# Attention probabilities split by rows and turned by transposing DMAs, with a new order on every engine

**Trace summary.** One profiled execution on the slowest core, in us unless ns is written; L12 is line 12 of the kernel. 1 busy time (PEld: TensorE's weight loads), 2 busy tenths in 40 slices (PEclk: granted clock), 3 DMA queues, 4 the chain that ended last, 5 costly groups with the idle time before them and its releaser, 6 DMA issues.

```text
span 1013.1 us, 21178 instructions
## 1 busy us (share of the span) xinstructions
PE 894.1 (88%) x5376; PEld 521.0 (51%) x5376; DVE 847.8 (84%) x2222; ACT 653.4 (64%) x1141; POOL 393.6 (39%) x617
## 2 busy tenths in 40 slices
PE   0019999917999999999999999999999999999996
PEld 0019999903455555555555555555555555555542
DVE  7998999805888888888888888888888888888884
ACT  5716666624676767776676777776766777666652
POOL 1336666563333333333333333333333333333420
PEclk9999999957999999999999999999999999999998
DMA  1002222192344444333333444444444333333433
GB/s 37 0 13 61 66 66 65 41 132 55 83 112 111 114 115 109 104 104 104 104 104 104 114 114 112 119 121 114 114 114 114 104 104 104 104 104 104 108 100 104
DMA packets 237168, 95.52 MB, mean 94 GB/s; under 512 B 215393, under 2 KB 224993, under 8 KB 237153
## 3 DMA queue, kind: packets, MB, share of 16 engines
q1 hardware_dynamic: 227664, 92.20, 34.3%
q0 software_dynamic: 9488, 3.15, 2.9%
HBM read 15.09 MB, written 16.78 MB: 31 GB/s over the span
## 4 chain that ended last, share of the span: by engine, by line
PE 74%; POOL 2%; DVE 2%; issue 1%; ACT 1%; DMA 1%; POOLq 0%; DVEq 0%; SPq 0%; ACTq 0%
PE bank L827 21%; PE bank L838 11%; PE bank L64 8%; PE bank L756 6%; PE bank L801 6%; PE bank L757 5%; PE bank L802 5%; PE bank L758 5%; PE bank L803 5%; PE bank L813 1%; POOL up L686 1%; DVE hidden L1043 0%; DVE p_lo L1010 0%; DMA hidden_t<-hidden 0%; DMA yt<-y 0%
## 5 line engine op out<-in xcount | busy, mean ns | idle before, releaser
L827 PE MATMUL bank<-up,yt 128*128 128x512 bf16 x1024 | 236.7, 379 | 2.3 <-DMA yt<-y 1.5
L518 PE MATMUL mix<-p,q 128*128 128x128 f32 x512 | 103.1, 283 | 78.5 <-DVE q L475 78.5
L699 POOL TENSOR_SCALAR scale<-moments 128x1 f32<-128x1 f32 x128 | 28.3, 221 | 335.3 <-DVE moments L984 335.0
L827 PEld LDWEIGHTS bank<-up,yt 128*128 128x128 f16 x1024 | 100.0, 98 | 109.5 <-DMA yt<-y 1.9
L1043 DVE SCALAR_TENSOR_TENSOR hidden<-bank,gates,silu 128x128 bf16<-128x128 f32 x512 | 143.6, 343 | 9.6 <-ACT silu L893 9.5
L888 ACT ACTIVATE p_hi<-bank 128x512 f16<-128x512 f32 x128 | 69.6, 595 | 111.3 <-PE bank L64 111.3
L997 DVE TENSOR_REDUCE neg_max<-bank 128x1 f32<-128x512 f32 x128 | 88.2, 689 | 60.9 <-PE bank L758 60.9
L838 PE MATMUL bank<-down,hidden_t 128*128 128x512 bf16 x512 | 121.9, 381 | 3.6 <-DMA hidden_t<-hidden 2.0
L518 PEld LDWEIGHTS mix<-p,q 128*128 128x128 f32 x512 | 78.7, 194 | 83.8 <-issue 83.8
L756 PE MATMUL bank<-x_hi 128*128 128x512 f16 x256 | 98.4, 384 | 23.5 <-POOL x_lo L713 21.5
L905 ACT ACTIVATE x_hi<-bank,shift,scale 128x512 f16<-128x512 f32 x64 | 49.5, 773 | 83.8 <-POOL shift L704 83.8
(11 more groups left out here) (147 smaller groups left out, 1761.8 us busy)
## 6 DMA issues: line engine op xcount, KB each, us to landing
out<-h_t SPq DMA_DIRECT2D x64, 256.0 KB, 2.1
h<-h_t SPq DMA_DIRECT2D x31, 512.0 KB, 3.2
c<-in_c SPq DMA_DIRECT2D x128, 64.0 KB, 2.2
up<-in_w POOLq DMA_DIRECT2D x16, 128.0 KB, 4.4
down<-in_w POOLq DMA_DIRECT2D x1, 1024.0 KB, 11.0
yt<-y SPq DMA_TRANSPOSE x64, 2.7
hidden_t<-hidden SPq DMA_TRANSPOSE x64, 2.7
xt_lo<-x_lo SPq DMA_TRANSPOSE x32, 2.8
```

The source lines that it names most:

```text
L518: last = nc.tensor.matmul(PS[2 * p + s][:, h * P:(h + 1) * P], W[term][s][:, h, :, :].rearrange("p a1 a0 -> p (a1 a0)"), W["p"][p][:, :, s ...
L827: last = mm(F[2 * half + w][:], W["yt"][:, c, 0, k, :], W["up"][:, k, half, w, :], start=(k == 0), stop=(k == LC - 1))
```

**Starting point.**

- time, median of 3 runs: 1016.69 us (1015.14 to 1017.28)
- time of the profiled execution; its span: 1015.29 us; 1013.1 us
- TensorE busy (matmul): 894.1 us, 88%
- VectorE busy: 847.8 us, 84%
- ScalarE busy: 653.4 us, 64%
- GpSimd busy: 393.6 us, 39%
- chain that ended last: PE 74% of the span
- hardware DMA queue: 227664 packets, 34.3% of 16 engines

**Reference program.**

```python
# x: (32, 256, 64, 2); h, result: (32, 256, 512), f32
h = tok(x, log_dt, log_w_real, w_imag, 512)      # K = 2 Re sum_n C (exp(dtA)-1)/w exp(dtA l)
def attn(x):                                      # x = layernorm(h), per batch 256 x 512
    scores  = einsum('bci,bcj->bij', x, x)        # 512 x 512 per batch
    weights = softmax(scores, axis=-1)
    return einsum('bij,bcj->bci', weights, x)     # context: sum over j
h = h + attn(layernorm(h))
def ffn(x, router_w, w1, w2, w3):                 # 8 experts, top 2, 256 tokens of 512 per batch
    top, selected = top_k(x @ router_w.T, 2); top = softmax(top)
    # in bf16: routed = (silu(x w1[e]) * (x w3[e])) @ w2[e], weighted by top, summed over the two
h = h + ffn(layernorm(h))
```

**Modification.** The row of probabilities stays unturned until it is split. ScalarE makes the high f16 part from the f32 exponentials in SBUF, with the inverse of the row sum as its scale; VectorE makes the low part in one instruction (multiply by the inverse, subtract the high part). Both parts of 128 rows lie side by side in `p_parts`, and one transposing DMA (128 rows, 1024 columns of f16) writes them to `p_t`, four a batch. The TensorE transposes, the VectorE division, and two identity matrices go. The router's sums move from the output bank to bank `A[2]`, the banks of scores and context are dealt out anew, and TensorE, ScalarE, VectorE, GpSimd and the DMA queue each have a new order, in which the router of a batch opens the next step.

```diff
+                def turn_parts(b, i):                                  # SyncE's queue
+                    if not first(b):
+                        sp.wait_ge(context_ready, HC * b)
+                        sp.sem_inc(sp_held, 1)
+                    sp.wait_ge(p_lo_ready, LC * b + i + 1)
+                    sp.sem_inc(sp_held, 1)
+                    sp.dma_start_transpose(W["p_t"][:, i, :, :, :].rearrange("j n k t -> j (n k) t"),
+                                           W["p_parts"][:, PART_SLOT[i], :, :].rearrange("t n l -> t (n l)"))\
+                        .then_inc(parts_turned[i], DMA)
...
-                def turn_probs(b, i):                                  # TensorE
...
-                    for j in range(LC):
-                        last = transpose(nc, A[TURN_BANK[i]][:, j * P:(j + 1) * P], W["probs"][:, i, j * P:(j + 1) * P],
-                                         ident, start=(j == 0), stop=(j == LC - 1))
-                    last.then_inc(probs_turned, 1)
...
                 def probs_hi(b, i):                                    # ScalarE
-                    act.wait_ge(probs_turned, LC * b + TURN_PLACE[i])
-                    S.activation(W["p_hi"][:, :, i * P:(i + 1) * P],
-                                 A[TURN_BANK[i]][:].rearrange("j (k i) -> j k i", k=LC), ACT.Copy).then_inc(p_hi_ready, 1)
+                    act.wait_ge(inverse_ready, LC * b + i + 1)
...
+                    if i == 2:
+                        act.wait_ge(parts_turned[0], DMA * b + DMA)
+                    if i == 3:
+                        act.wait_ge(parts_turned[1], DMA * b + DMA)
+                    S.activation(W["p_parts"][:, PART_SLOT[i], 0, :], W["probs"][:, EXP_SLOT[i], :], ACT.Copy,
+                                 scale=W["row_inv"][:, i:i + 1]).then_inc(p_hi_ready, 1)
...
-                def divide(b, i):                                      # VectorE
-                    dve.wait_ge(exp_ready, LC * b + EXP_PLACE[i])
-                    V.reciprocal(W["row_inv"][:, i:i + 1], W["row_sum"][:, i:i + 1]).then_inc(att_chain, 1)
-                    dve.wait_ge(att_chain, LC * b + DIVIDE_PLACE[i])
-                    V.tensor_scalar(W["probs"][:, i, :], W["probs"][:, i, :], W["row_inv"][:, i:i + 1], None, ALU.mult)\
-                        .then_inc(probs_ready, 1)
+                def inverse(b, i):
+                    dve.wait_ge(exp_ready, LC * b + i + 1)
+                    V.reciprocal(W["row_inv"][:, i:i + 1], W["row_sum"][:, i:i + 1]).then_inc(inverse_ready, 1)

                 def probs_lo(b, i):
-                    dve.wait_ge(p_hi_ready, LC * b + HI_PLACE[i])
-                    cols = slice(i * P, (i + 1) * P)
-                    V.tensor_tensor(W["p_lo"][:, :, cols], A[TURN_BANK[i]][:].rearrange("j (k i) -> j k i", k=LC),
-                                    W["p_hi"][:, :, cols], ALU.subtract).then_inc(p_lo_ready, 1)
+                    dve.wait_ge(p_hi_ready, LC * b + i + 1)
+                    V.scalar_tensor_tensor(out=W["p_parts"][:, PART_SLOT[i], 1, :], in0=W["probs"][:, EXP_SLOT[i], :],
+                                           scalar=W["row_inv"][:, i:i + 1], in1=W["p_parts"][:, PART_SLOT[i], 0, :],
+                                           op0=ALU.mult, op1=ALU.subtract).then_inc(p_lo_ready, 1)
```

More of the change, by code:

```diff
@@ L295, in _ @@
             S.activation(T["sh"][:], T["rad"][:], ACT.Sin, scale=0.5).then_inc(sines_ready, 1)
-            act.wait_ge(consts_set, 8)
+            act.wait_ge(consts_set, 6)
             for some in LO_HALVES:
@@ L540, in tower @@
     A, F, O_BANK = (PS[0], PS[1], PS[6]), PS[2:6], PS[7]
-    SCORE_BANK, TURN_BANK, H_BANK, CONTEXT_BANK = (0, 2, 1, 2), (0, 1, 2, 1), (0, 2), (0, 1)
-    SCORE_PLACE, MAX_PLACE, EXP_PLACE = (2, 1, 3, 4), (2, 1, 3, 4), (2, 1, 3, 4)
-    DIVIDE_PLACE, TURN_PLACE, HI_PLACE, LO_PLACE = (2, 1, 3, 4), (1, 2, 3, 4), (1, 2, 3, 4), (1, 2, 4, 3)
+    SCORE_BANK, H_BANK, CONTEXT_BANK = (0, 1, 1, 2), (0, 1), (2, 0)
+    EXP_SLOT, PART_SLOT = (0, 1, 2, 0), (0, 1, 0, 1)
+    R_BANK = A[2]
     weights_here = sem("weights_here")
@@ L549, in tower @@
     x_turned = sem("x_turned")
+    h_kept = sem("h_kept")
     moments_ready = [sem("x_moments_ready"), sem("y_moments_ready")]
@@ L562, in tower @@
     exp_ready = sem("exp_ready")
-    probs_ready = sem("probs_ready")
-    probs_turned = sem("probs_turned")
+    inverse_ready = sem("inverse_ready")
+    parts_turned = [sem(f"parts_turned{i}") for i in range(LC)]
     p_hi_ready = sem("p_hi_ready")
@@ L599, in final, with late @@
         return isinstance(b, int) and b == B - 1
+    def late(b, n):
+        return isinstance(b, int) and b >= B - n
     def run(engine, step):
@@ L657, in load_h @@
                             .then_inc(h_here, DMA)
+                if t is not None:
+                    turn_x(t, 1)
                 if a is not None:
                     load_h(a)
+                if t is not None:
+                    turn_x(t, 0)
+                if v is not None:
+                    turn_gated(v, 0)
                 if u is not None:
                     turn_y(u, 0)
+                if t is not None:
+                    turn_parts(t, 0)
+                    turn_parts(t, 1)
                 if v is not None:
@@ L667, in step @@
                 if t is not None:
[L668 to L671, removed]
+                    turn_parts(t, 2)
+                    turn_parts(t, 3)
                 if v is not None:
@@ L717, in low @@
                         pool.dma_start(W["down"][:], D["w2"].rearrange("e f d -> f e d")).then_inc(weights_here, DMA)
+                if v is not None:
+                    low(1, v, 1)
                 if t is not None:
                     norm(t, 0, 1)
+                    low(0, t, 0)
+                    low(0, t, 1)
                 if u is not None:
                     norm(u, 1, 0)
-                if t is not None:
-                    low(0, t, 1)
-                if u is not None:
+                    low(1, u, 0)
                     norm(u, 1, 1)
-                    low(1, u, 0)
-                    low(1, u, 1)
                 if a is not None:
                     norm(a, 0, 0)
-                    low(0, a, 0)
             run(pool, step)
@@ L743, in scores @@
                     pe.wait_ge(x_lo_ready, HC * b + HC)
-                    if i == 0 and not first(b):
-                        pe.wait_ge(h2_ready, HC * b - 1)
[L746 to L752, removed]
@@ L753, in scores @@
-                    bank = A[SCORE_BANK[i]][:]
+                    if i == 0:
+                        pe.wait_ge(h_kept, HC * b + 2)
+                    if i == 1:
+                        pe.wait_ge(h_kept, HC * b + 1)
+                    if i == 2:
+                        pe.wait_ge(exp_ready, LC * b + 2)
+                    if i == 3 and not early(b, 1):
+                        pe.wait_ge(h2_ready, HC * b - 1)
+                    rows, cols = slice(i * P, (i + 1) * P), slice(0, L)
+                    bank = A[SCORE_BANK[i]][:, cols]
@@ L754, in scores @@
                     for c in range(HC):
                         hi, lo = W["x_hi"][:, c, :], W["x_lo"][:, c, :]
-                        mm(bank, hi[:, rows], hi, start=(c == 0), stop=False)
-                        mm(bank, hi[:, rows], lo, start=False, stop=False)
-                        last = mm(bank, lo[:, rows], hi, start=False, stop=(c == HC - 1))
+                        mm(bank, hi[:, rows], hi[:, cols], start=(c == 0), stop=False)
+                        mm(bank, hi[:, rows], lo[:, cols], start=False, stop=False)
@@ L759, in scores @@
+                        last = mm(bank, lo[:, rows], hi[:, cols], start=False, stop=(c == HC - 1))
                     last.then_inc(scores_ready, 1)
-                def turn_probs(b, i):
[L762 to L770, removed]
-                    for j in range(LC):
-                        last = transpose(nc, A[TURN_BANK[i]][:, j * P:(j + 1) * P], W["probs"][:, i, j * P:(j + 1) * P],
-                                         ident, start=(j == 0), stop=(j == LC - 1))
-                    last.then_inc(probs_turned, 1)
@@ L779, in turn_h @@
                     h = T["h_t"][:, 0, :, :] if first(b) else W["h"][:]
[L780 to L783, removed]
+                    if c == 0 and not early(b, 2):
+                        pe.wait_ge(h2_ready, HC * b - 2)
+                    if c == 1 and not early(b, 1):
+                        pe.wait_ge(exp_ready, LC * b - 1)
                     for m in range(M):
@@ L790, in context @@
                     if c == 0:
-                        pe.wait_ge(p_lo_ready, LC * b + LC)
+                        for i in range(LC):
+                            pe.wait_ge(parts_turned[i], DMA * b + DMA)
                         for n in range(2):
                             pe.wait_ge(xt_here[n], DMA * b + DMA)
[L794 to L798, removed]
+                    if c == 0 and not early(b, 1):
```

(149 more changed lines are left out.)

47 lines of the change are left out of this document (5 added, 42 removed).

**Estimate beforehand.** TensorE, without idle time, was taken as the bound: 2.1 us a step freed less 0.7 us of waits is 1.4 us, times 32 is 46 us, so about 971 us, with a range from 947 to 1003.

**Effect.** Change in run time: +1.4%.

The changed kernel takes 1030.14 us, median of 4 runs (1028.96 to 1031.52), beside 1016.57 us of the kernel before (4 runs as well): a ratio of 1.0135, 95% interval 1.0122 to 1.0147. It is 1.35% slower, where 971 us was forecast. The profiled execution took 1028.96 us.

A forecast was written before the change was run, and what follows sets the result against it.

The forecast's parts named there:

- TensorE bounds, so 2.1 us of a step of 24.1 come free, and 22.0 us are left: Tower steps: TensorE has no idle time; removing 16 f32 transposes saves 2.1 us a step, 68 us over 32 batches.
- TensorE will wait about 0.7 us a step: TensorE in the tower: new waits of about 0.7 us a step, leaving 1.4 us of the 2.1 us gained.
- ScalarE's two extra table loads take part of the gain: ScalarE: alternating Exp and Silu four times a step adds two 1.283 us loads, making about 19.5 us of a 22.0 us step.
- Ten transposes a step keep the DMA engines under 0.65 busy: DMA engines: six a step and the copies keep them 0.40 busy; four more, 2.7 us to landing, stay under about 0.65.
- The low part costs what it did, and VectorE falls to 19.3 us a step: VectorE: losing the division saves 1.9 us a step; the low part stays about 0.684 us; busy falls from 21.2 to 19.3.
- The way to a slower kernel that was named: ScalarE's order: waits of about 7 us, less 1.9, on 19.5 us give a 24.6 us step, about 1033 us; chance slower 0.11.

**Why the prediction was wrong.**

**The main cause.** The change removes 16 transposes a step from TensorE, and the step does not become shorter (23.78 us before, 23.75 after), because the new order closes a loop through SyncE's in-order queue that is itself 23.6 to 23.8 us long. Before the change hidden's second half stood ahead of x's transposes in this queue. Now the transposes of x stand first and wait for the context of the batch ahead; behind them stand the copy of h, hidden's first half, y and the first two of the new transposes; behind those the transpose of hidden's second half, whose landing releases the down matmuls; and behind these TensorE runs router, two scores and the context. In the turn of 23.63 us the queue's seven issues take 10.2 us, the last transpose from its issue to its landing 2.75 us, TensorE's part 10.6 us. The two new transposes alone hold the queue for 2.95 us of that (two times 1.23 us and the gaps). With one copy (0.51 us, of h) moved ahead of x's transposes and nothing else changed, the queue's part fell to 9.2 us, the step to 23.22 us and the kernel from 1030.1 to 1006.9 us, the gain in the first steps included. The same move ended TensorE's own wait for that copy, 0.35 us a step; no run separates the two, but TensorE's wait for hidden came after that one, and hidden waited for the queue alone.

**Why it is slower and not equal.** With the middle of the tower level, the ends decide. The first router came 7.4 us later, the steps next to the ends cost 4.9 us more (1.9 and 3.0), and after the last router it took 2.6 us more; the middle gave back 0.8 us. The filling, up to the first router, is the same queue: the copy of h for the second batch stood behind a transpose of x, landed 9.64 us after its issue among the loads of the weights, and held up TensorE. With that copy first in the queue the first router came at 262.4 us instead of 269.2 (261.8 before the change). The emptying is another matter. Nearly all of the 3.0 us of the last five steps are in the last one (24.1 us for 21.0). Behind the last router the order of SyncE's queue is not on the chain any more, only the landing of one transpose: TensorE stood without work for 4.9 us, and the granted clock was 0.58 in the mean of the next 8 us (1.2 GHz for most of them), so that sixteen expert matmuls took 6.48 us, for 3.6 us in the tower. No run separated these parts.

**Step by step.**
- "TensorE bounds, so 2.1 us of a step of 24.1 come free, and 22.0 us are left": half right. TensorE was the bound before. Both sizes were a little too large, and the errors cancel: the step was 23.78 us (27 table loads in 650 us counted it too coarsely), and the busy time of the transposes overlaps the matmuls behind them. On the chain of the kernel before, which goes on with the next matmul's start, the 16 transposes of a step take 0.87 and 0.92 us.

```profile
946.70 0.87 PE bank L64 x8
...
950.13 0.92 PE bank L64 x8
```

  That is 1.8 us, and TensorE's own work would be a step of about 22.0 us, an estimate from 23.78 less 1.8.
- "TensorE will wait about 0.7 us a step": this is the term that failed. It lost about 23.75 - 22.0 = 1.8 us, all that was freed. The profile counts 1.0 us a step of that as idle; most of the rest is that matmuls start 0.22 us apart but are counted as 0.38 us long, so that each of some four waits a step costs up to 0.16 us more than its idle time. The term was guessed from ScalarE's load, the small number of slots and x's parts, and no loop was followed round: of 12.9 us idle in 300, 6.3 were for hidden's landings and 4.4 for h's, and only 1.9 lay ahead of the scores, which need x's parts. The sum had a slip besides, 1.4 times 32 is 45 and not 46 us, which changes nothing.
- "ScalarE's two extra table loads take part of the gain": they came (four a step for two, 1283 ns each), but they are not the cause. With Silu replaced by a copy, and so no load at all, the kernel still took 1021.0 us and its chain was the same loop, at 23.43 us a step.
- "Ten transposes a step keep the DMA engines under 0.65 busy": right, 0.61, and the new transposes landed in 2.8 us, for 2.7 us of y's before. What was not counted is that one queue issues them all, 1.23 us each, in a fixed order; a busy share of the engines says nothing of that.
- "The low part costs what it did, and VectorE falls to 19.3 us a step": the first is wrong, 957 ns in the mean for 684, or 1.1 us a step more; but it is not on the loop. At most it lengthened x's low part on GpSimd, behind which the scores stood for up to 0.3 us a step. VectorE fell to 19.2 us all the same, by luck: four small operations of the gates, not in the sum, took 286 ns each instead of 508, 0.9 us a step less.
- The way to a slower kernel that was named, ScalarE's waits staying as long as they were, with a step of 24.6 us and 1033 us, gives nearly the measured time by another cause. The step was 23.75 us, of which ScalarE was busy 19.7, and the time was lost at the ends; the agreement is chance.

**How far the loop explains the loss.** It explains why nothing was gained at 23.75 us. It does not stand alone: with x's turned parts in two sets of buffers, so that their transposes no longer wait for the context just ahead, and the copy of h first, the chain runs through ScalarE's high parts and GpSimd's low part of x, and the step stays at 23.31 us; with Silu replaced by a copy as well, and so no table loads, a third loop, from the router through the second normalisation to the same queue, holds it at 22.88 us. Which further edit would bring it to 22.0 us stays open; one that was not tried is another place in the queue for hidden's second half, ahead of the new transposes.

**What to carry to other kernels.**

Where one engine is the bound and has no idle time, work taken from it comes back only if every closed loop of waits is shorter than its new load: before predicting, follow the fixed order of each queue round one step, from a buffer's release to the next, and add up issues, landings and matmuls. A DMA queue is an engine with an order of its own; price it by the time of its issues, not by the busy share of the DMA engines, and put first what waits for nothing. When a trace shows a chain that repeats the same pieces every step, take one piece out of it and see whether the step follows; then look at where the chain has gone.

**What the runs showed of the hardware.**

A transposing DMA of 128 x 1024 f16 elements held SyncE's sequencer for 1.23 us in most places, but for 1.53 us in the median right behind the copy of h (x's second transpose of the changed kernel; 1.23 us with that copy moved ahead of both), the copy of h (512 KB) for 0.51 us, a store (256 KB) for 0.35 us; with the waits in between the next transpose began about 1.5 us after one.

The low part of the probabilities on VectorE (f32 and f16 operands, both in SBUF) takes 0.74 us by itself and up to 1.65 us where GpSimd works on x's low part, which then takes 1.47 us in the median, for 1.16 us before. Both in one stretch of the changed kernel, and VectorE without x's low part beside it in another:

```profile
599.91 2.31 DVE L1027 SCALAR_TENSOR_TENSOR p_parts<-probs,row_inv,p_parts 128x512 f16<-128x512 f32 x2 [0.97 <-ACT p_parts L906]
599.98 1.70 POOL L729 TENSOR_TENSOR x_lo<-whole,x_hi 128x512 f16<-128x512 f32 x1
...
612.49 0.74 DVE L1027 SCALAR_TENSOR_TENSOR p_parts<-probs,row_inv,p_parts 128x512 f16<-128x512 f32 x1
```

The Trainium skill, SBUF — State Buffer, section "SBUF: two separate sides", says that VectorE and GpSimd share a pair of ports that one instruction holds to its end, and that a VectorE operation with two SBUF inputs takes part in this against a GpSimd operation that reads SBUF; the rows above agree (2.31 us for two that take 0.74 us each alone).

Before the change VectorE read one operand of the low part from PSUM and took 0.684 us, with GpSimd at 1.16 us.
